# Attention over 64 graphs: head scores as four 32-row products, and the work laid out by slots

### What is the reference?

```python
def _L1_gnn_ref(h, W, adj):
    B, N, IN_DIM, OUT_DIM, H = (2, 2048, 128, 128, 4)
    HEAD_DIM = OUT_DIM // H
    Bn, Nn, _ = h.shape
    qkv = h @ W
    qkv = qkv.reshape(Bn, Nn, 3, H, HEAD_DIM).transpose(2, 0, 3, 1, 4)
    q, k, v = (qkv[0], qkv[1], qkv[2])
    mask = jnp.where(adj == 0, -jnp.inf, 0.0)
    scores = jnp.einsum('bhid,bhjd->bhij', q, k) / np.sqrt(HEAD_DIM) + mask
    attn = jax.nn.softmax(scores, axis=-1)
    out = jnp.einsum('bhij,bhjd->bhid', attn, v)
    return out.transpose(0, 2, 1, 3).reshape(Bn, Nn, OUT_DIM)
x = _layernorm(x + _L0_gnn_ref(x, adj, ...), axis=-1)
x = _layernorm(x + _L1_gnn_ref(x, L1_gnn_W, adj), axis=-1)
```

### What was edited?

The attention is written anew around a running number of slots `n`. A step of graph `t` stands in the slots `t + 12 + offset` (`graph_at`), a step of group `g` in slot `4g + offset` (`group_at`); twelve slots lie between the last LSTM steps instead of eight.

- The scores of a graph are four products of 32 rows (one per head) with a moving operand of 128 columns, into four banks, instead of one of 128 rows and 512 columns into one bank. `k_exp`, its zeros and its four copies per group are gone; the keys are copied once, as they come.
- There is one set of scores and one bank of weighed sums, where there were two of each; keys, queries and values share a bank.
- ScalarE now copies the values and makes the rounded half `x1t_hi`, both of which VectorE did. VectorE's statistics go by graph or by two graphs over several slots instead of by four in one slot, and its order within a slot is changed, so that an operation and the one that needs it are apart.
- GpSimd normalizes four graphs at once for the first normalization, two and two for the second; `resid` and the small statistics are doubled, `x1` has four buffers, `q_t` and `k_t` two.

Of the rewritten functions only the new lines are shown.

```diff
-        resid = part(early, 2, 1)[:, 0]
-        x1_t = part(early, 3, 1)[:, 0]
-        x1 = part(early, 4, 3)
-        q_t = part(early, 7, 3)
-        v_aug = early[:, 10 * BANK:16 * BANK].rearrange("p (r b h w) -> p r b h w", r=3, b=GB, h=HEADS)
-        k_exp = early[:, 16 * BANK:28 * BANK].rearrange("p (r h c) -> p r h c", r=3, h=HEADS)
+        resid = part(early, 2, 2)
+        x1_t = part(early, 4, 1)[:, 0]
+        x1 = part(early, 5, 4)
+        q_t = part(early, 9, 2)
+        k_t = part(early, 11, 2)
...
         out_tile = part(late, 11, 3)
-        stats = sb("stats", [128, GB, 6])
-        moments = sb("moments", [128, 2, GB, 2])
+        stats = sb("stats", [128, 2, 2, GB, 6])
+        moments = sb("moments", [128, 2, 2, GB, 2])
         var_eps = sb("var_eps", [128, 2, GB])
-        rstd = sb("rstd", [128, 2, GB])
-        shift = sb("shift", [128, 2, GB])
+        rstd = sb("rstd", [128, 2, 2, GB])
...
+        HEAD = 12
+        SLOTS = HEAD + B + 7
         AX, H0, U, H1 = range(4)
         GATES_AT, OTHER_GATES_AT = 4, 0
-        TRANSPOSES, K_AND_V, Q, SCORES, PROB_T, WEIGHED = 0, 1, 2, 3, 5, 6
+        TRANSPOSES, KQV, PROB_T, WEIGHED, SCORES = 0, 1, 2, 3, 4
...
+        def graph_at(n, later):
+            t = n - HEAD - later
+            return [t] if 0 <= t < B else []
+        def group_at(n, offset):
+            g, beside = divmod(n - offset, GB)
+            return [g] if beside == 0 and 0 <= g < NG else []
...
-        SLOTS_AFTER = {0: [0], 2: [1], 3: [2, 3], 5: [4], 6: [5, 6, 7]}
-        PE_SLOTS_AFTER = {**SLOTS_AFTER, 6: [5, 6], 7: [7]}
-        POOL_SLOTS_AFTER = {0: [0], 2: [1], 3: [2, 3, 4], 5: [5], 6: [6, 7, 8]}
+        SLOTS_AFTER = {0: [0, 1, 2], 2: [3], 3: [4, 5, 6], 4: [7], 5: [8], 6: [9, 10], 7: [11]}
+        PE_SLOTS_AFTER = {0: [0, 1, 2], 2: [3], 3: [4, 5, 6], 4: [7], 5: [8], 6: [9], 7: [10, 11]}
...
-                if s.p == SKIPS and pair.number == 0:
-                    share = 18 * BANK // (2 * SKIPS)
-                    at = 10 * BANK + (2 * s.k + s.stream) * share
-                    nc.gpsimd.memset(early[:, at:at + share], 0.0).then_inc(ones_made, 1)
-                    if s.last and s.stream == 1:
-                        pool.wait_ge(ones_made, 2 * SKIPS)
-                        nc.gpsimd.memset(v_aug[:, :, :, :, HD:HD + 1], 1.0).then_inc(ones_made, 1)
+                if s.p == SKIPS and pair.number == 0 and s.last and s.stream == 1:
+                    nc.gpsimd.memset(v_aug[:, :, :, :, HD:HD + 1], 1.0).then_inc(ones_made, 1)
...
+            def attention_slot(n):
+                for g in group_at(n, 6):
+                    inverse_deviation(0, g)
+                for t in graph_at(n, 4):
+                    g, slot = t // GB, t % GB
+                    pool.wait_ge(attended_made, seen(t + 1))
+                    if g >= 3:
+                        pool.wait_ge(out_made, seen(g - 2))
+                    nc.gpsimd.tensor_tensor(y[:, g % 3, of(slot)], attended[:, t % 2], x1[:, g % 4, of(slot)],
+                                            ALU.add).then_inc(y_made, 1)
+                for g in group_at(n, 9):
+                    pool.wait_ge(x1t_out, seen(g + 1))
+                    pool.wait_ge(q_made, seen(g))
                     alone(pool)
                     nc.gpsimd.tensor_tensor(x1t_lo[:], x1_t, x1t_hi[:].bitcast(F32), ALU.subtract).then_inc(x1t_lo_made, 1)
+                for g in group_at(n, 21):
+                    inverse_deviation(1, g)
+                for g in group_at(n, 7):
+                    pool.wait_ge(shift_made[0], seen(g + 1))
+                    if g >= 4:
+                        pool.wait_ge(x1t_made, seen(g - 3))
+                        pool.wait_ge(y_made, seen((g - 3) * GB))
+                    alone(pool)
+                    normalize(0, g, x1[:, g % 4], resid[:, g % 2], range(GB)).then_inc(x1_made, 1)
+                for g in group_at(n, 22):
+                    pool.wait_ge(shift_made[1], seen(g + 1))
+                    pool.wait_ge(stored[g % 3], seen(16 * (g // 3)))
+                    alone(pool)
+                    if g == NG - 1:
+                        normalize(1, g, out_tile[:, g % 3], y[:, g % 3], range(3, GB)).then_inc(out_made, 1)
+                    else:
+                        normalize(1, g, out_tile[:, g % 3], y[:, g % 3], range(2))
+                for g in group_at(n, 24):
+                    if g < NG - 1:
+                        normalize(1, g, out_tile[:, g % 3], y[:, g % 3], range(2, GB)).then_inc(out_made, 1)
+                for g in group_at(n, 0):
+                    if g == 0:
                         pool.wait_ge(state_lo_made, seen(STEPS_BEFORE[SKIPS] + 2 * SKIPS))
+                    elif g == PAIR_GROUPS:
                         pool.wait_ge(state_lo_made, seen(ALL_STEPS))
+                    pool.wait_ge(ht_made, seen(g))
                     alone(pool)
+                    cols = of(g, GC)
                     nc.gpsimd.tensor_tensor(graphs_together(h_sum), graphs_apart(seq_hi[:, cols].bitcast(F32)),
                                             graphs_apart(seq_lo[:, cols].bitcast(F32)), ALU.add).then_inc(hsum_made, 1)
+            lstm_phase(pool, lstm_step, attention_slot)
+            for n in range(HEAD, SLOTS):
+                attention_slot(n)
...
                     activate_gates(first_lstm_step(g))
                     tanh_of_cell(first_lstm_step(g))
-            def attention_slot(g, b):
-                if slot_exists(g, b, 1):
-                    m = (b - 1) % 2
-                    act.wait_ge(max_made, seen(g.times(GB, b)))
-                    act.wait_ge(probt_made, seen(g.times(GB, b - 2)))
+            def attention_slot(n):
+                for t in graph_at(n, 1):
+                    m = t % 2
+                    act.wait_ge(max_made, seen(t + 1))
+                    act.wait_ge(probt_made, seen(t - 1))
                     for h in range(HEADS):
                         last = nc.scalar.activation(by_head(prob[:, m])[:, h], by_head(masked[:, m])[:, h],
                                                     ACT.Exp, bias=neg_max[:, m, h:h + 1])
                     last.then_inc(prob_made, 1)
-                if slot_exists(g, b, 2):
-                    m = b % 2
-                    act.wait_ge(probt_made, seen(g.times(GB, b - 1)))
-                    act.wait_ge(weighed_made, seen(g.times(GB, b - 3)))
-                    nc.scalar.activation(prob_t[:, m], bank[:, PROB_T], ACT.Copy).then_inc(probt_out, 1)
-                if b == 0 and exists(g, -1):
-                    act.wait_ge(x1t_made, seen(g.times(1, 2)))
-                    act.wait_ge(v_made, seen(g.times(1, 1)))
-                    act.wait_ge(x1t_lo_made, seen(g.times(1, 1)))
+                for t in graph_at(n, 2):
+                    act.wait_ge(probt_made, seen(t + 1))
+                    act.wait_ge(weighed_made, seen(t - 1))
+                    nc.scalar.activation(prob_t[:, t % 2], bank[:, PROB_T], ACT.Copy).then_inc(probt_out, 1)
+                for g in group_at(n, 8):
+                    act.wait_ge(x1t_made, seen(g + 1))
+                    act.wait_ge(q_made, seen(g))
+                    act.wait_ge(v_made, seen(g))
+                    act.wait_ge(x1t_lo_made, seen(g))
+                    nc.scalar.activation(x1t_hi[:], bank[:, TRANSPOSES], ACT.Copy)
                     nc.scalar.activation(x1_t, bank[:, TRANSPOSES], ACT.Copy).then_inc(x1t_out, 1)
-                if b == 2 and exists(g, -1):
-                    nxt = g.ring(3, 1)
-                    act.wait_ge(k_made, seen(g.times(1, 2)))
-                    if g.number >= 2:
-                        act.wait_ge(scores_made, seen(g.times(GB, -4)))
-                    act.wait_ge(ones_made, 2 * SKIPS + 1)
-                    for h in range(HEADS):
-                        rows = of(h, HD)
-                        last = nc.scalar.activation(k_exp[rows, nxt, h], bank[rows, K_AND_V], ACT.Copy)
-                    last.then_inc(k_spread, 1)
-                    act.wait_ge(q_made, seen(g.times(1, 2)))
-                    nc.scalar.activation(q_t[:, nxt], bank[:, Q], ACT.Copy, scale=HD ** -0.5).then_inc(q_out, 1)
+                for g in group_at(n, 9):
+                    act.wait_ge(v_made, seen(g + 1))
+                    act.wait_ge(ones_made, 1)
+                    if g >= 3:
+                        act.wait_ge(weighed_made, seen((g - 2) * GB))
+                    nc.scalar.activation(v_aug[:, g % 3, :, :, 0:HD].rearrange("p b h w -> p (b h) w"),
+                                         bank[:, KQV].rearrange("p (n w) -> p n w", w=HD), ACT.Copy).then_inc(v_out, 1)
+                for g in group_at(n, 10):
+                    act.wait_ge(k_made, seen(g + 1))
+                    if g >= 2:
+                        act.wait_ge(scores_made, seen((g - 1) * GB))
+                    nc.scalar.activation(k_t[:, g % 2], bank[:, KQV], ACT.Copy).then_inc(k_out, 1)
```

(210 more changed lines are left out.)

117 lines of the change are left out of this document (17 added, 100 removed).

### What does the profiler show before the change?

How to read it: one execution, slowest core, us unless ns; L and a number is a source line. 1 busy time by engine, 2 the same in 40 slices (tenths; PEclk the granted TensorE clock), 3 DMA queues, 4 the chain that set the end, 5 groups by cost and what they waited for, 6 DMA issues and landing times. The chain is left out here.

```text
span 547.6 us, 9304 instructions
## 1 busy us (share of the span) xinstructions
PE 510.6 (93%) x2884; PEld 415.6 (76%) x2884; DVE 416.3 (76%) x949; ACT 380.0 (69%) x796; POOL 298.4 (54%) x395
## 2 busy tenths in 40 slices
PE   5999999799999899999999987999999999999994
PEld 4888888587778888988777765677777777777773
DVE  1487788768787777777758687588888888888885
ACT  2678778667676576667557446778788888888783
POOL 1256657633323333224536367368788888877755
PEclk9999999999999999999999998899999999999998
DMA  5521110000000000000000000001111112111001
GB/s 155 154 59 39 43 36 0 21 1 1 0 1 1 1 1 1 2 0 1 0 2 0 21 0 19 20 21 40 40 40 38 41 40 64 53 40 41 19 21 57
DMA packets 29951, 15.54 MB, mean 28 GB/s; under 512 B 944, under 2 KB 29904, under 8 KB 29904
## 3 DMA queue, kind: packets, MB, share of 16 engines
q1 hardware_dynamic: 29408, 14.62, 9.2%
q10 hardware_dynamic: 496, 0.34, 0.3%
HBM read 10.76 MB, written 4.19 MB: 27 GB/s over the span
## 5 line engine op out<-in xcount | busy, mean ns | idle before, releaser
L589 ACT ACTIVATE late<-bank,gate_bias 128x512 f32<-128x512 f32 (+1 forms) x252 | 145.1, 640 | 32.2 <-PE bank L948 27.6
L474 POOL TENSOR_TENSOR seq_lo<-late,seq_hi 128x512 fp32r<-128x512 f32 (+1 forms) x36 | 44.5, 1236 | 99.2 <-DVE seq_hi L745 99.2
L894 PE MATMUL bank<-seq_lo,wih_hi 128*128 128x512 f32 (+1 forms) x252 | 93.4, 371 | 4.0 <-POOL seq_lo L500 4.0
L648 ACT ACTIVATE late<-late,neg_max 128x128 f32<-128x128 f32 x256 | 81.8, 394 | 20.1 <-DVE neg_max L832 20.1
L889 PE MATMUL bank<-seq_hi,wih_hi 128*128 128x512 f32 (+1 forms) x252 | 95.0, 377 | 0.0
L890 PE MATMUL bank<-seq_hi,wih_lo 128*128 128x512 f32 (+1 forms) x252 | 93.3, 370 | 0.0
L595 ACT ACTIVATE late<-late 128x512 f32<-128x512 f32 (+1 forms) x72 | 42.0, 584 | 65.2 <-DVE late L731 38.4
L474 POOL TENSOR_TENSOR state_lo<-late,state_hi 128x512 fp32r<-128x512 f32 (+1 forms) x36 | 44.3, 1229 | 68.9 <-DVE state_hi L745 68.8
L740 DVE SCALAR_TENSOR_TENSOR late<-late 128x512 f32<-128x512 f32 (+1 forms) x72 | 52.8, 734 | 32.1 <-ACT late L595 24.8
L727 DVE SCALAR_TENSOR_TENSOR late<-late 128x512 f32<-128x512 f32 (+1 forms) x72 | 61.0, 847 | 16.3 <-ACT late L589 15.7
L1012 PE MATMUL bank<-early 128*128 128x512 f32 x128 | 67.3, 608 | 0.0
(11 more groups left out here) (94 smaller groups left out, 1022.2 us busy)
## 6 DMA issues: line engine op xcount, KB each, us to landing
early<-in_x SPq DMA_DIRECT2D x32, 256.0 KB, 2.8
out_x<-late SPq DMA_DIRECT2D x16, 256.0 KB, 2.2
early<-in_L_gnn_Wih SPq DMA_DIRECT2D x1, 768.0 KB, 5.9
early<-in_L_gnn_Whh SPq DMA_DIRECT2D x1, 768.0 KB, 7.5
early<-in_L_gnn_Wih SPq DMA_DIRECT2D x1, 256.0 KB, 3.0
wqkv<-in_L_gnn_W ACTq DMA_DIRECT2D x1, 192.0 KB, 4.7
w<-in_L_gnn_Wg ACTq DMA_DIRECT2D x1, 64.0 KB, 2.1
adj_nat<-in_adj SPq DMA_DIRECT2D x1, 64.0 KB, 1.9
```

The costliest lines, as they stand in the source:

```text
L474: nc.gpsimd.tensor_tensor(lo, shaped(state[:, s.stream], s.p), hi.bitcast(F32), ALU.subtract).then_inc(state_lo_made, 1)
L589: nc.scalar.activation(gates[:, s.stream, gate, 0:COLS[s.p]], bank[:, gates_at(s, pair) + gate, 0:COLS[s.p]], ACT.Tanh, bias=gate_bias[:, ...
L648: last = nc.scalar.activation(by_head(prob[:, m])[:, h], by_head(masked[:, m])[:, h], ACT.Exp, bias=neg_max[:, m, h:h + 1])
L894: return nc.tensor.matmul(dst, hi, x_lo, start=False, stop=stop)
```

### What were the times without the change?

| | |
|---|---|
| time, median of 3 runs | 548.43 us (547.35 to 549.65) |
| profiled execution: time, span | 549.36 us, 547.6 us |
| TensorE matmul busy | 510.6 us (93%) |
| TensorE weight loads busy | 415.6 us (76%) |
| VectorE busy | 416.3 us (76%) |
| ScalarE busy | 380.0 us (69%) |
| GpSimd busy | 298.4 us (54%) |
| mean granted TensorE clock | 0.987 |

### What happened to the run time?

Run time went down by 3.5%.

The changed kernel takes 528.96 us (median of 4 runs, 528.83 to 529.99), the kernel before 548.73 us beside it: a ratio of 0.9646, with a 95% interval of 0.9622 to 0.967, or 19.8 us less. The profiled execution has a span of 527.3 us.

What follows compares the result with a forecast made beforehand. TensorE was taken to bound the attention; sixteen groups at 11.2 us instead of 12.55 save 16 x 1.35 = 21.6 us, with little change in LSTM and end, giving 526.8 us; predicted 526.5 us, range 511 to 541.

Steps and rivals of the forecast that it cites:

- That TensorE bounded the attention: Steady attention before the change: TensorE busy 12.2 of 12.55 us per group, some 0.3 us waiting behind ScalarE's key copies.
- The size of the overlap: Score products: eight 128-column passes on different rows and banks overlap by half, 0.58 us instead of 1.16 in a row.
- the 0.34 us that was forecast: Scores of each graph: TensorE held 0.58 us instead of 0.92, a gain of 0.34 per graph and 1.4 per group.
- The group time: Steady attention after the change: TensorE about 10.9 us plus some 0.3 us waiting, 11.2 us per group of four graphs.
- The wait: Steady group after the change: some 0.3 us of waiting, since all four engines are near 10 us.
- That GpSimd would be the bound: Steady attention, by the skill page's 3.07 times: passes take 0.38 us, GpSimd's 10.1 us bounds, time near 512 us.
- That the LSTM steps change by little: LSTM steps ahead of the attention: little change, as the same work is done there.
- That the end changes by little: End of the kernel: little change, as the same work is done there.
- The other side: Score passes do not overlap, 1.16 us instead of 0.92: 15.4 us more, 563.8 us; slower by over 0.5% had chance 0.08.

### Why the prediction came out as it did

**The main cause.** The attention was bounded by TensorE, and the four 32-row products of a graph run at the same time: their eight passes take 0.43 us, where the single product with spread keys held the engine for 0.92 us. With the four products put on the same 32 rows (which leaves out the scores of three heads), and all else as it was, the passes took 1.08 us and the kernel 570.2 us: 41 us slower than the changed kernel, and 4% slower than the kernel before. So without the overlap there is no gain: a group of four graphs then takes 13.19 us, where the kernel before needs 12.55 and the changed one 11.13. What the new order of the work gives by itself, with the old score product left in, was not run; TensorE's three steps per graph, below, account for 4 x 0.33 = 1.3 of the 1.42 us that a group gains.

**That TensorE bounded the attention** was right. It was given 12.2 us of a group's 12.55, the rest being a wait behind ScalarE's four key copies. The kernel before with one key copy instead of four took 542.3 us against 548.2, with 12.20 us per group and TensorE busy 39.69 of 40 us: taking the copies out is worth only that wait, some 6 us. The chain of that run goes in part through VectorE and GpSimd, so it does not show by itself that TensorE alone was the bound. For the new order of work it is shown: with all products on the same rows the four score steps of a group cost 4 x 0.65 = 2.6 us more, and the group grew from TensorE's own 10.67 us (below) to 13.19.

**The size of the overlap** was assumed to be a half (0.58 us for eight passes), with no row behind it. Measured it was 0.43 against 1.08 us in a row, a factor of 2.5. The gain at the scores is therefore larger than the 0.34 us that was forecast: 0.49 between starts of products (0.92 to 0.43), 0.54 between starts of weight loads (0.97 to 0.43). But more than a third of it is lost beside them, which the forecast put at nothing. Between starts of weight loads, the three TensorE steps of a graph (weighted sums, scores, transposes) took 2.19 us before and 1.86 after, a net 0.33 us: the weighted sums ahead of the scores grew from 0.89 to 1.04 us and the transposes behind them from 0.33 to 0.39. The weighted sums took 1.04 us as well with all four products on the same rows, so that price is not one of the overlap. The forecast 0.34 was met by luck, through two errors that cancel. The Trainium skill, page "TensorE: Matmul & The Clock Gate", section "Measured speedup vs the span model", has 3.07 for four products of 32 rows at 512 columns. The trace agrees in kind, with 2.5 here at 128 columns of fp32.

**The group time** was forecast as 11.2 us and measured as 11.13. The wait was put at 0.3 us, because all engines would be busy for about 10 us of a group, and is 0.46 us with one definite cause: VectorE computes the shift of the second normalization ahead of the weighted result and stands 1.10 us for the power that GpSimd computes, and TensorE's weighted sums and GpSimd's next addition wait behind it. With this one operation moved to the end of its slot the kernel took 524.0 us instead of 529.0. There a group takes 10.67 us, TensorE has no gap (40.00 of 40 us) and the steady chain runs through TensorE alone, so 10.67 is TensorE's own part, which was put at 10.9. That GpSimd would be the bound, the reading by which the time was to be near 512 us, failed: GpSimd is busy 9.9 us of the group, and the steady chain runs through it only because of this wait. The passes took 0.43 us and not the 0.38 of that reading, and it left out the loss beside them.

**That the LSTM steps change by little** was wrong, and is the step that failed. The LSTM product that the last gates wait for starts 1.4 us earlier than before. But from there to the first graph's weighted result the changed kernel needs 22.9 us where the kernel before needs 17.0, and so this result came 4.5 us later. ScalarE takes the first key copy ahead of the last LSTM gates, while TensorE makes the product it copies after the last LSTM products: ScalarE stood idle for 4.2 us and began the gates 3.6 us after the start of that LSTM product. In the kernel before it is 0.43 us. With this copy put behind the gates the kernel took 524.3 us against 528.9 on the same chip, and the same way took 19.8 us against 23.0. So the copy's place is 3.2 us of the loss.

The other 2.8 us stay open. From 340 to 350 us TensorE's granted clock was 0.50 in the changed kernel, the lower level (1.2 GHz), and 0.69 in the kernel before. At the lower level two TensorE steps on the chain that ended last, four transposes and the eight passes of a values product, took 1.11 and 2.08 us, where they take 0.60 and 1.06 in the steady stretch. No run separates the clock from the order of the first groups' work.

**That the end changes by little** was right: 6.7 us behind the last weighted result in both kernels.

**The sum.** Forecast: 21.6 us from sixteen groups and nothing elsewhere, 526.5 us. Measured: 24.8 us between the first and the last graph, 4.5 given back where the LSTM ends and the attention begins, nothing behind the last graph, 529.0 us. Of the 24.8 us, 22.4 are the steady rhythm (63 graphs at 1.42 us for four), 1.9 lie in the first group and 0.5 in the last ones, where the kernels do not run in that rhythm. The time lies within 2.5 us of the forecast by luck, because two misses of 3.2 and 4.5 us pull in opposite directions; either alone would still have left it in the range.

**The other side** was named rightly: passes that do not overlap, at 563.8 us. With the overlap taken away the kernel took 570.2; eight passes in a row cost 1.08 us there, and TensorE was busy without a gap.

### What carries over to other kernels?

Four products that contract over 32 rows each, on different rows and banks, beat one product with spread operands here, where TensorE was the bound. Count what the steps beside them lose (0.21 of 0.54 us here), and measure the overlap with all products put on the same rows. An engine that is 98% busy (39.09 of 40 us) can still wait: look in the timeline for an operation that stands, in another engine's program order, ahead of work that does not need it, and move it. Order alone was worth 5.0 us in one place here and some 3 us in another. Where two phases meet, compare the order of the same slot on all engines: one copy that stood ahead of the gates, while its product came after them, held the last LSTM step for 3 us. And look at TensorE's granted clock there before the whole loss is put down to order.

### What did the runs show of the hardware?

- Weight loads of different rows run together too: the eight 32-row loads of a graph took 0.31 us in the changed kernel and 0.96 us when all were for the same rows.
- Where the LSTM ends and the attention begins, TensorE stood for 3.0 us (ahead of 338.60 us) and 3.2 us (ahead of 342.63 us) in the changed kernel, and its granted clock fell: it was 1.00 from 330 to 335 us, 0.67 from 335 to 340, and 0.50, the level of 1.2 GHz throughout, from 340 to 350. From 340 to 350 us it was 0.69 before the change, and 0.71 with the key copy behind the gates. The eight passes of the values took 2.08 us at the lower level and 1.06 us in the steady stretch.
